# A fourth memory head read from an SBUF table, one chunk of four heads per unit, shared buffers and newly placed ticks

## What was changed

`DENSE` goes from 3 to 4, so a sequence has 4 gathered and 4 dense heads, 64 gathers of rows in place of 80, and 32 units in place of 24; a unit is now one chunk with its four heads, so that its sums are single 512-column matmuls instead of two or three narrower ones. VectorE adds all gathered heads, and TensorE's identity sums are gone. To make room in SBUF, several tiles become views of others: `m_t` of `l_t`, `scores2` and the spare halves of the ranking of `picked`, `chosen` of `cand3`, `s_r1` of `wgt1`, `ao` of `k_t`, `ao_t` of `q_t`, `x4` of `x3`, the token tiles of `sim`. All ticks are new. No function is added.

```diff
-DENSE = 3
+DENSE = 4
 GATHERED = HEADS - DENSE
 CHUNKS = KEYS * KEYS // 128
-BY_TENSOR = (2,)
-BY_VECTOR = [h for h in range(GATHERED) if h not in BY_TENSOR]
 SLOTS = 4
 UNITS = CHUNKS * DENSE // SLOTS
...
-    "PE dense": (0, 20.67, 22.56, 22.56, 23.4, 23.4, 23.58, 24.71, 31.36, 33.75, 33.75, 33.75, 33.75, 33.75, 33.8,
...
-    "PE sums": (70.3, 101.94, 107.02, 107.02,),
...
+    "PE dense": (5.79, 12.76, 12.76, 12.76, 17.23, 17.23, 17.23, 18.05, 22.16, 22.98, 22.98, 22.98, 24.39, 25.91,
...
-        m_t = sb("m_t", [T, SSM_HEADS, T])
+        m_t = l_t
...
-        scores2 = sb("scores2", [T, GROUPS, KEYS])
...
-        picked = sb("picked", [T, DENSE * KEYS * TOP * 3 // 4])
+        half = DENSE * KEYS * TOP
+        picked = sb("picked", [T, half * 7 // 8])
+        scores2 = picked[:, 0:GROUPS * KEYS].rearrange("p (g k) -> p g k", g=GROUPS)
...
-        chosen = sb("chosen", [T, DENSE, NCAND])
+        chosen = cand3
...
-        s_r1 = sb("s_r1", [128, DT])
...
+        s_r1 = wgt[1][:, :, :].rearrange("p c t -> p (c t)")[:, 0:DT]
+
+        quarter = half // 4
         spare16 = picked[:, :].bitcast(I16)
-        gaps = spare16[:, 0:half].rearrange("p (h i r) -> p h i r", h=DENSE, i=KEYS)
...
+        gaps = spare16[:, quarter:quarter + half].rearrange("p (h i r) -> p h i r", h=DENSE, i=KEYS)
...
-        ao = sb("ao", [T, HEADS, D])
-        ao_t = sb("ao_t", [2 * D, HEADS // 2, T])
+        ao = k_t[:, :, :].rearrange("p a t -> p (a t)").rearrange("p (h d) -> p h d", h=HEADS)
+        ao_t = q_t
...
-        x4 = sb("x4", [T, D])
+        x4 = x3
...
                 pe.wait_ge(dense_out_ready, n)
-                for h in BY_VECTOR:
+                for h in range(GATHERED):
                     pe.wait_ge(params_landed, 16)
                     pe.wait_ge(kv_used[h], counts)
...
-            def sums(n, turn, k):
-
-
-                for j, h in enumerate(BY_TENSOR):
-                    yield
-                    count = value(pe, (n - 1) * GATHERED + h + 1)
-                    pe.wait_ge(params_landed, 16)
-                    pe.wait_ge(scaled_ready, count)
-                    for t in range(TOP):
-                        if t % 4 == 0 and t > 0:
-                            yield
-                        ins = mm(ps_acc[:, DT + j * T:DT + (j + 1) * T], ident, kv[:, h, t, :], start=False,
-                                 stop=(t == TOP - 1), skip_group_check=True)
-                    ins.then_inc(kv_used[h], 2)
...
-            each_sequence(pe, "PE", mixer, nothing, dense, sums, after)
+            each_sequence(pe, "PE", mixer, nothing, dense, nothing, after)
...
-                dve.wait_ge(kv_used[BY_TENSOR[-1]], count)
-                by_pe = slice(BY_TENSOR[0], BY_TENSOR[-1] + 1)
-                pe_sums = ps_acc[:, DT:DT + len(BY_TENSOR) * T].rearrange("p (h d) -> p h d", d=2 * D)
-                V.tensor_copy(kk[:, by_pe, :], pe_sums[:, :, 0:D])
-                V.tensor_copy(vv[k][:, by_pe, :], pe_sums[:, :, D:2 * D])
...
-                for h in BY_VECTOR:
+                for h in range(GATHERED):
```

More of the change, by code:

```diff
@@ L46 @@
 TICKS = {
[L47 to L53, removed]
@@ L54 @@
-    "ACT after": (0, 4.29, 13.05, 13.1, 24.19, 33.22, 35.78, 38.22, 38.22, 53.27, 61.37, 61.37, 61.37, 68.64, 68.64,
[9 rows of a table removed]
[L64 to L69, removed]
@@ L70 @@
-    "DVE after": (4.13, 19.27, 19.27, 29, 32.5, 33.28, 39.74, 47.45, 49.24, 53.87, 53.87, 56.22, 58.24, 88.58, 93.74,),
+    "SP after": (82,),
+    "ACT mixer": (11.07, 16.39, 17.38, 29.6, 35.62, 36.39, 43.99,),
+    "ACT select": (2.63, 49.22,),
+    "ACT dense": (6.49, 12.41, 12.41, 18.42, 24.07, 26.36, 26.36, 26.71, 27.89, 27.89, 27.89, 30.5, 38.52, 41.92,
+        44.29, 47.38, 50.83, 53.93, 54.94, 57.95, 68.01, 68.01, 73.81, 73.81, 89.68, 92.77, 95.49, 105.68, 109.17,
+        109.17, 109.17, 110, 110, 110,),
@@ new lines @@
+    "ACT sums": (0, 16.76, 17.61, 19.02, 25.71, 25.71, 27.2, 27.57, 35.75, 45.21, 48.45, 50.27, 68.86, 70.88, 81.57,
+        91.54, 92.5, 100.75, 103.15, 107.88,),
+    "ACT after": (5.6, 8.28, 15.67, 17.49, 26.45, 28.32, 31.11, 39.98, 39.98, 48.74, 55.61, 55.61, 56.78, 58.3,
[9 rows of a table added]
+    "DVE mixer": (6.45, 17.03, 17.03, 22.25, 23.91, 24.74, 34.41, 40.82, 46.4, 48.91, 48.91, 50.24, 67.5, 70.08,
+        77.22,),
+    "DVE select": (0.99, 6.1, 11.41, 17.78, 32.22, 32.57, 34.38, 45.22, 45.22, 54.63, 54.63, 58.08, 61.91, 74.83,
+        75.23, 75.23, 85.6, 97.92,),
@@ L71 @@
+    "DVE dense": (2, 107.74,),
+    "DVE sums": (23.95, 23.95, 47.16, 61.54, 66.93, 81.54, 88.62, 88.62, 88.62, 88.62, 95.38, 95.52, 100.93, 101.46,
+        110, 110,),
+    "DVE after": (4.63, 14.43, 16.54, 21.2, 24.42, 24.42, 36.62, 45.68, 48.87, 50.16, 52.5, 61.07, 61.94, 76.4,
+        95.33,),
 }
@@ L165, in build_program @@
         w_scores = sb("w_scores", [D, GROUPS * KEYS])
[L166 to L169, removed]
         ids_t = sb("ids_t", [T, SEQS + 1], U32)
@@ L257, in build_program @@
         wgt = [sb(f"wgt{k}", [128, SLOTS, T]) for k in range(2)]
-        half = DENSE * KEYS * TOP
+        s_r1 = wgt[1][:, :, :].rearrange("p c t -> p (c t)")[:, 0:DT]
+        quarter = half // 4
         spare16 = picked[:, :].bitcast(I16)
-        gaps = spare16[:, 0:half].rearrange("p (h i r) -> p h i r", h=DENSE, i=KEYS)
-        best8 = spare16[:, half:half + half // 2].rearrange("p (h i r) -> p h i r", h=DENSE, i=KEYS)
-        low16 = scores2[:, :, :].rearrange("p g k -> p (g k)").bitcast(U16)
-        quarter = half // 4
+        gaps = spare16[:, quarter:quarter + half].rearrange("p (h i r) -> p h i r", h=DENSE, i=KEYS)
+        best8 = spare16[:, quarter + half:quarter + half * 3 // 2].rearrange("p (h i r) -> p h i r", h=DENSE, i=KEYS)
+        low16 = picked[:, :].bitcast(U16)
         best4 = [low16[:, s * quarter:(s + 1) * quarter].rearrange("p (h i r) -> p h i r", h=DENSE, i=KEYS) for s in range(2)]
-        best2 = spare16[:, 0:quarter].bitcast(U16).rearrange("p (s h i r) -> p (s h) i r", s=2, h=DENSE, i=KEYS)
-        best1 = spare16[:, quarter:quarter + quarter // 2].bitcast(U16).rearrange("p (s h i) -> p (s h) i", s=2, h=DENSE)
+        both4 = low16[:, 0:2 * quarter].rearrange("p (s i r) -> p s i r", s=2 * DENSE, i=KEYS)
+        best2 = low16[:, 2 * quarter:3 * quarter].rearrange("p (s h i r) -> p (s h) i r", s=2, h=DENSE, i=KEYS)
+        best1 = low16[:, 3 * quarter:3 * quarter + quarter // 2].rearrange("p (s h i) -> p (s h) i", s=2, h=DENSE)
         kk = sb("kk", [T, HEADS, D])
@@ L276, in build_program @@
         prob = sim
+        tok_i = sim[:, 0, :].bitcast(I32)[0:SEQS, :]
+        tok_f, tok_ok, tok_clip = (sim[0:SEQS, c, :] for c in range(1, 4))
         psum_row = sb("psum_row", [T, HEADS])
@@ L1348, in select @@
                 done()
-                both4 = low16[:, 0:2 * quarter].rearrange("p (s i r) -> p s i r", s=2 * DENSE, i=KEYS)
                 V.tensor_tensor(best2, both4[:, :, :, 0:2], both4[:, :, :, 2:4], ALU.min)
@@ L1380, in dense @@
                 keys_read(n)
-                count = value(dve, n * 2)
                 dve.wait_ge(params_landed, 16)
                 dve.wait_ge(acc_ready, n)
-                dve.wait_ge(params_landed, 16)
-                dve.wait_ge(kv_used[BY_TENSOR[-1]], count)
-                by_pe = slice(BY_TENSOR[0], BY_TENSOR[-1] + 1)
-                pe_sums = ps_acc[:, DT:DT + len(BY_TENSOR) * T].rearrange("p (h d) -> p h d", d=2 * D)
-                V.tensor_copy(kk[:, by_pe, :], pe_sums[:, :, 0:D])
-                V.tensor_copy(vv[k][:, by_pe, :], pe_sums[:, :, D:2 * D])
                 for h in range(DENSE):
```

## What the kernel has to compute

```python
q = (x @ Wq_pk).reshape(b, n, P, HEADS, DIM_KEY).transpose(2, 0, 1, 3, 4)
sim = jnp.einsum('pbnhd,pkhd->pbnhk', q, pk_keys)           # P = 2, HEADS = 8, 64 keys a side
scores, idx = jax.lax.top_k(sim, PK_TOPK)                   # 16
index = (idx0[..., :, None] + idx1[..., None, :]).reshape(...)   # idx1 = idx[1] * 64: 4096 rows a head
score = (scores[0][..., :, None] + scores[1][..., None, :]).reshape(...)
final_scores, pk_idx = jax.lax.top_k(score, FINAL_TOPK)     # 16
final_scores = jax.nn.softmax(final_scores, axis=-1)
k = jnp.einsum('bnhk,bnhkd->bnhd', kv_scores, keys_table[ind])
v = jnp.einsum('bnhk,bnhkd->bnhd', kv_scores, values_table[ind])
# then causal softmax attention with q = x @ Wq, and out @ Wo
```

## Where the time went without the edit

| | before |
|---|---|
| time, median of 3 runs | 13942.16 us (13937.56 to 13942.26) |
| profiled execution: time / span | 13936.65 us / 13934.7 us |
| PE (TensorE matmul) busy | 10712.2 us, 77% |
| DVE (VectorE) busy | 10906.7 us, 78% |
| ACT (ScalarE) busy | 9271.6 us, 67% |
| POOL (GpSimd) busy | 10549.0 us, 76% |
| chain that ended last | PE 28%, DVE 19%, POOL 19%, ACT 15%, issue 13%, DVEq 5% |
| DMA | 716.72 MB, mean 51 GB/s |
| granted TensorE clock, mean | 0.881 |

### Its profile

How to read it: one execution, slowest core, us unless ns; L and a number is a source line. 1 busy time by engine, 2 the same in 40 slices (tenths; PEclk the granted TensorE clock), 3 DMA queues, 4 the chain that set the end, 5 groups by cost and what they waited for, 6 DMA issues and landing times.

```text
span 13934.7 us, 295959 instructions
## 1 busy us (share of the span) xinstructions
PE 10712.2 (77%) x75558; PEld 8713.6 (63%) x76834; DVE 10906.7 (78%) x54041; ACT 9271.6 (67%) x23934; POOL 10549.0 (76%) x10372
## 2 busy tenths in 40 slices
PE   4777777777777777777777777777787777777777
PEld 3666666666666666666666666666666666666665
DVE  6877778777777787887777777787777777777885
ACT  4666666666666666666666666666666666666665
POOL 4777777777777777777777777777777777777776
PEclk9988988888888889988888888888888888888988
DMA  2222222222222222222222222222222222222221
GB/s 60 51 52 51 52 52 52 52 52 52 52 51 51 51 52 52 51 52 52 51 52 52 51 51 52 51 51 51 51 52 52 52 51 51 51 52 51 51 52 41
DMA packets 357653, 716.72 MB, mean 51 GB/s; under 512 B 184384, under 2 KB 186560, under 8 KB 355520
## 3 DMA queue, kind: packets, MB, share of 16 engines
q0 software_dynamic: 333824, 681.71, 22.9%
q1 hardware_dynamic: 21952, 13.86, 0.4%
HBM read 690.71 MB, written 4.19 MB: 50 GB/s over the span
## 4 chain that ended last, share of the span: by engine, by line
PE 28%; DVE 19%; POOL 19%; ACT 15%; issue 13%; DVEq 5%; another core or an unknown queue 1%; DMA 0%; ACTq 0%; POOLq 0%; SPq 0%
POOL kv L542 18%; PE bank L1038 7%; ACT kv L747 6%; PE bank L1003 5%; DVEq L1069 5%; ACT sim L643 2%; PE bank L996 2%; DVE newton L1079 2%; DVE picked L1297 2%; DVE row_f L1301 2%; DVE kv L1404 1%; PE bank L894 1%; DVE rstd L1081 1%; PE bank L901 1%; ACT wgt L727 1%
## 5 line engine op out<-in xcount | busy, mean ns | idle before, releaser
L542 POOL DMA_INDIRECT kv<-memory_table,rows x10240 | 10425.0, 1018 | 3196.4 <-issue 3113.5
L1038 PE MATMUL bank<-table,wgt 128*128 128x128 f32 x24576 | 3521.6, 289 | 6.5
L1038 PEld LDWEIGHTS bank<-table,wgt 128*128 128x128 f32 x24576 | 3215.9, 201 | 118.0 <-issue 18.1
L727 ACT ACTIVATE wgt<-bank 128x512 f32<-128x512 f32 x3072 | 1824.1, 594 | 2064.8 <-PE bank L1008 1425.4
L747 ACT ACTIVATE kv<-kv,weight 128x128 f32<-128x128 f32 x10240 | 3130.7, 394 | 1.4 <-DMA kv<-memory_table,rows 1.4
L1003 PE MATMUL bank<-s_hi,sel 128*128 128x256 bf16 (+2 forms) x6144 | 1721.9, 288 | 664.2 <-ACT wgt L727 654.3
L714 ACT ACTIVATE short<-bank,short_col 128x512 bf16<-128x512 f32 x3072 | 2095.5, 682 | 0.0
L1003 PE MATMUL bank<-s_mid,sel 128*128 128x256 bf16 (+2 forms) x6144 | 1766.9, 288 | 0.0
L1003 PE MATMUL bank<-s_lo,sel 128*128 128x256 bf16 (+2 forms) x6144 | 1717.9, 287 | 0.0
L996 PE MATMUL bank<-stair,sel 128*128 128x256 bf16 (+2 forms) x6144 | 1249.0, 287 | 79.9 <-issue 18.3
L1404 DVE TENSOR_TENSOR kv<-kv 128x1024 f32<-128x1024 f32 (+2 forms) x1536 | 1201.7, 782 | 124.3 <-issue 60.0
(11 more groups left out here) (286 smaller groups left out, 20032.9 us busy)
## 6 DMA issues: line engine op xcount, KB each, us to landing
kv<-memory_table,rows POOLq DMA_INDIRECT x10240
out<-h SPq DMA_DIRECT2D x128, 32.0 KB
feat<-feature_table,feat_idx POOLq DMA_INDIRECT x128, 3.2
params_sb<-params SPq DMA_DIRECT2D x1, 1944.5 KB, 10.0
kv<-params SPq DMA_DIRECT2D x1, 1280.0 KB, 5.7
tok_i<-tokens SPq DMA_DIRECT2D x1, 64.0 KB, 9.6
table<-memory_table SPq DMA_DIRECT2D x1, 0.5 KB, 31.0
```

Of the source, the lines that this page charges most:

```text
L542: pool.indirect_dma_start(kv[:, h, t, :], None, memory_table, bass.IndirectOffsetOnAxis(rows[k][:, h, t:t + 1], 0)).then_inc(kv_landed[h], 16)
L727: nc.scalar.activation(wgt[u % 2][:, :, :].rearrange("p c t -> p (c t)"), ps_s[:, :], ACT.Exp).then_inc(wgt_ready, 1)
L1038: ins = mm(ps_acc[:, h * T:(h + 1) * T], wgt[u % 2][:, j, :], table[:, h, c, :], start=(c == 0 and h == 0), stop=(c == CHUNKS - 1), skip_g ...
```

## Measured

The kernel now needs 0.85% less time.

| | before | after |
|---|---|---|
| time, median | 13940.83 us (13937.56 to 13942.26, 4 runs) | 13820.71 us (13816.65 to 13827.97, 4 runs) |
| ratio | | 0.9915, 95% interval 0.9898 to 0.9932 |
| first store to last, 127 rounds | 13571.6 us, 106.9 a round | 13472.6 us, 106.1 a round |
| PE busy per sequence (busy / 128) | 83.7 us | 96.2 us |
| round less PE busy | 23.2 us | 9.9 us |

The account below looks back on a forecast made before the run. The prediction took GpSimd's gathers to set the old round and TensorE the new: 95 us busy plus 9 us waiting, with VectorE at some 100 us, about 104 us a round, 13300 us over 128 sequences; range 12900 to 13800 us.

Parts of the forecast that it names:

- The gathers run back to back, so every other engine has slack: GpSimd's 80 row gathers fill 106.4 of a round's 108.9 us; taking 16 away leaves 85 us, so GpSimd no longer binds.
- TensorE becomes the next bound at about 95 us busy: TensorE's 83.4 us a round gains 16.2 us from 8 units and loses 4.3 us of identity sums.
- TensorE idles 9 us: TensorE loses 9.3 us a round before transposing the probabilities, during ScalarE's eight exponentials; no unit can run then.
- 95 + 9 us, a little less as the clock rises: TensorE's work plus its wait, slightly less where denser work raises its clock (0.881 on average): about 104 us a round.
- 104 us x 128 sequences = 13300 us: The whole kernel's time: a round of about 104 us, or 13300 us over 128 sequences.
- VectorE occupying "close to 100 us": VectorE's ranking and finding add 1 to 2 us, near 88 us busy; drains and queue gaps make it close to 100.
- ScalarE near 78 us, 4 us more: ScalarE's 74.1 us a round gains 10.2 us for units and loses 16 row scalings of about 0.39 us each.
- The way to the slower side, TensorE keeping its idle time at 15450 us: In-order queues keep TensorE's 25.6 us idle: 121 us a round; partial form, 14100 us, likelier; chance of slower 0.10.

## Looking back

### Why the prediction was right in its direction and wrong in its size

The main cause of the small gain: the 16 gathers taken away were worth almost nothing alone, and TensorE's added work ate nearly all that the new order freed. Taking 15 of 80 gathers out of the old kernel brought 13950.8 to 13890.4 us: 0.2 us of a round of 106.9 by the two traces, and a shorter start (first store at 344 us, 362 before). The changed kernel in the old order took 15478.9 us, 118.9 us a round. The new order brought that to 106.1. So: -0.2 for the gathers, +12.2 for the added head with all that comes with it, -12.8 for the order, -0.8 us net. The steps hold in this sequence only: with 24 units in place of 32 the new order was worth some 4 us.

The prediction took GpSimd as the only holder of the round, let TensorE follow it, and added up the new round from TensorE's work and one wait.

- **"The gathers run back to back, so every other engine has slack": the step that failed.** The row was read rightly, 106.4 us of gathers in each round, and GpSimd did become free. That the others had slack didn't follow. With 65 gathers in place of 80 the round was still 106.7 us, and TensorE idled 22.8 us of it in place of 23.2: hardly any of its idle time came from the gathers. The in-order queues, with waits across engines, formed a second loop of nearly the same length. No busy share shows that (TensorE and VectorE at 77% and 78%), but the chain that ended last does: over the whole run before it lay on GpSimd for 19% and on waits called "issue" for 13%, and on TensorE, VectorE and ScalarE for 28, 19 and 15%. Where the gathers alone hold the round they have most of it: in the old kernel with one score matmul of three left out, 57% and 21%. Asked for one round alone (7000 to 7107 us), the chain of the kernel before follows only the gathers, so a short window of it can mislead.
- **TensorE becomes the next bound at about 95 us busy: right.** It is busy 96.2 us a sequence (12313.9 / 128). The rise of 12.5 us is near the 11.9 forecast from eight units of 2.03 us less 4.3 us of identity sums. That it binds is shown by leaving out one of the three score matmuls of each unit: 13285.6 us.
- **TensorE idles 9 us: near in number, by luck.** The prediction kept one wait of 9.3 us, for the softmax, beside which it held no unit could run, and let the rest of 25.6 us vanish once GpSimd no longer bound. TensorE is idle 9.9 us, but for another reason and in other places. The new order, not the missing gathers, took the waits away, the softmax wait (0.1 us left) among them; what is left is mostly at the handover between two sequences' units, 3.3 us of it for `vh_t`, a tile of the embedding that ScalarE makes after its eight exponentials. In the old order the changed kernel has TensorE idle for 25.6 us.
- **"95 + 9 us, a little less as the clock rises": a term too low by 2 us a round, 270 us in all.** Work came to 1.2 us more than 95 and idle time to 0.9 us more than 9, and the clock gave nothing back: its mean rose only from 0.881 to 0.886. The handover runs mostly at 1.2 GHz, with granted clocks of 0.66 and 0.54 in two stretches of 10 us with waits of 0.4 to 3.4 us; the product of probabilities and values (128x64, fp32), which falls into it, went from 273 to 423 ns, 1.7 us a round. The Trainium skill, TensorE: Matmul & The Clock Gate, section "HAM oscillation — how this bites in real kernels", has waits put TensorE back to its slow level, and the trace agrees that the low clock follows such waits. No run changed the clock alone, so what holding it up would give stays open.
- **104 us x 128 sequences = 13300 us: a missed term, 250 us.** The filling of the pipeline was left out: the first store is issued at 352 us, and 127 rounds follow. The same 103.9 us a round makes 352 + 127 x 103.9 = 13547 us. The old total over 128 (108.9 us) had been taken for the round, which was 106.9.
- **VectorE occupying "close to 100 us": near, and it bounds what could be had.** Its busy time rose by 1.5 us a round, within the +1 to +2 forecast. With one score matmul of three left out, the chain is on VectorE for 46% and on its queue for 11% at a round of 101.9 us; with 24 units it is 44% and 11% at 102.7 us. One Newton step for three on VectorE, 5.3 us less work, gave only 2.2 us, because TensorE binds there.
- **ScalarE near 78 us, 4 us more: too high.** Its busy time rose by 1.8 us a round (9271.6 to 9505.2 us in all). It is on the chain for 5%, so nothing hangs on it.
- **The way to the slower side, TensorE keeping its idle time at 15450 us:** not what happened, but the mechanism is real. The changed kernel in the old order took 15478.9 us with 25.6 us of TensorE idle time a round.

The shared buffers brought no wait of their own in the diff, and the changed kernel in the new order has TensorE idle only 9.9 us a round; no run undid them, so that they cost nothing is not shown.

The Trainium skill, Perfetto Trace Analysis, section "Identifying the Most-Contended Engine", looks for the busiest engine by occupancy, for TensorE by its weight loads and the arithmetic it does. In this case VectorE and GpSimd stood at 78 and 76% before and TensorE's weight loads at 63%, which would put VectorE first. The ranking didn't tell what held the round; taking gathers away, and changing the order, did.

### What to carry to other kernels

When one engine of a pipeline never waits, it is one holder of the round; how far the others lie behind is unknown until its load is cut in a run. Here they lay 0.2 us behind. Look also at the share of that engine in the chain over the whole run: 19% was a sign that it wasn't alone. With in-order queues, count a change as work added to the engine that binds plus idle time that the new order removes: here +12.5 us and -13.3 us on TensorE. Take the round from the distance of two recurring instructions, and add the fill of the pipeline once.

### What was not expected

Less work on VectorE made TensorE's matmuls faster: with one Newton step for three, the same 72741 TensorE instructions were busy 12005.8 us in place of 12313.9, at a mean clock of 0.905 in place of 0.886. And leaving out eight of 32 units cut TensorE's busy time by 16.2 us a round but the round by 3.4 us only, with the mean clock down to 0.829.
